# Five of the eight tiles of the second FFN computed in the attention's cycles, with the scores of four heads in one pass

## What was changed

The attention becomes 144 cycles, one chunk each. In each cycle TensorE first computes the scores of the chunk three ahead (both tiles at once, the four heads taken in turn, after a wait for the exponential two tiles behind), then the values of this chunk, then one piece of the second FFN. From cycle 60 on, windows of 18 cycles each hold one tile of the second FFN: five times a first product (w1) and a second product (w3) in separate cycles, four cycles with second-layer products, and one cycle each for the attention's output projection, the transpose, the router and the gates' transpose of the next tile. All these pieces share one psum bank (psX), so VectorE copies each w1 product to SBUF before the w3 product may be written. In these tiles silu is made from ScalarE's tanh and one more VectorE product; the norm and one of the two copies of the transposed tile go from ScalarE to VectorE. The values' sums now have one bank instead of two, so the chunks are put in another order and the halves of a round are copied out one after the other. Tiles 5, 6 and 7 are computed behind the attention as a straight list. The gates, hidden and gated buffers of the second FFN get places of their own, since the probabilities hold the former ones. The transfers of SyncE, and the masks and gatings of GpSimd, are put into the same cycles.

The core of the diff:

```diff
-AHEAD = 6
-BEFORE = ATT_TILES - RING
+AHEAD = 3
 TOP = 5
 STACK_IN = 16 * 9
 CHUNKS_OF = [
     [(0, 0, 512, 0)],
-    [(0, 512, 512, 0)],
     [(1, 128, 384, 0), (3, 384, 128, 384)],
     [(2, 256, 256, 0), (6, 768, 256, 256)],
+    [(0, 512, 512, 0)],
     [(1, 512, 512, 0)],
     [(2, 512, 512, 0)],
     [(3, 512, 512, 0)],
     [(4, 512, 512, 0)],
     [(5, 640, 384, 0), (7, 896, 128, 384)],
 ]
+CYCLES = len(CHUNKS_OF)
 DIAGONAL = {c: [at for kb, q, n, at in parts if q == 128 * kb] for c, parts in enumerate(CHUNKS_OF)
             if any(q == 128 * kb for kb, q, n, at in parts)}
 MASKED = 2 * len(DIAGONAL)
-HALF_DONE = 3
-SUMMED_AFTER = {2 * c + 7: c for c in range(len(CHUNKS_OF))}
+HALF_DONE = 2
+WINDOW = 2 * CYCLES
+FIRST = 60
+BESIDE = 5
+FIRST_UP = {0: 0, 2: 1, 5: 2, 7: 3, 10: 4}
+SECOND_UP = {1: 0, 3: 1, 6: 2, 8: 3, 11: 4}
+DOWN = {13: (0, 1), 14: (2,), 15: (3,), 16: (4,)}
+PROJECT, TRANSPOSE, ROUTE, GATE = 4, 9, 12, 17
+def window(g):
+    return (g - FIRST) // WINDOW, (g - FIRST) % WINDOW
...
-        psO = ps[:, 6:8, :]
+        psO, psX = ps[:, 6, :], ps[:, 7, :]
...
+            def tanh(t, c):
+                n, o = t * CHUNKS + c, (t * CHUNKS + c) % 2
+                act.wait_ge(first_copied, n + 1)
+                if counted(n - 1):
+                    act.wait_ge(u_ready, n - 1)
+                act.activation(tb[:, o, :], first_c[o], ACT.Tanh, scale=0.5).then_inc(C.silu, 1)
...
+            for w in range(2 * AHEAD + 1):
+                exponentials(w)
+            for g in range(FIRST + BESIDE * WINDOW):
+                if 2 * (g + AHEAD) + 1 < ROUNDS * ATT_TILES:
+                    exponentials(2 * (g + AHEAD) + 1)
+                behind_first(g)
+                behind_second(g)
+                if 2 * (g + AHEAD) + 2 < ROUNDS * ATT_TILES:
+                    exponentials(2 * (g + AHEAD) + 2)
+                behind_third(g)
...
+            def copy_first(t, c):
+                n, o = t * CHUNKS + c, (t * CHUNKS + c) % 2
+                dve.wait_ge(first_up, n + 1)
+                if counted(n - 1):
+                    dve.wait_ge(C.silu, n - 1)
+                dve.tensor_copy(first_c[o], psX).then_inc(first_copied, 1)
+            def hidden_beside(t, c):
+                n, o = t * CHUNKS + c, (t * CHUNKS + c) % 2
+                dve.wait_ge(C.silu, n + 1)
+                dve.scalar_tensor_tensor(out=first_c[o], in0=tb[:, o, :], scalar=1.0, in1=first_c[o],
+                                         op0=ALU.add, op1=ALU.mult).then_inc(u_ready, 1)
+                dve.wait_ge(u_ready, n + 1)
+                dve.wait_ge(C.up, n + 1)
+                if c < ROUTED:
+                    if counted(t):
+                        dve.wait_ge(C.gated, (t - 1) * ROUTED + (c + 1))
+                    dst = C.hb[:, c, :]
+                else:
+                    if counted(t):
+                        dve.wait_ge(C.down, t * CHUNKS)
+                    dst = C.hg[:, c, :]
+                dve.scalar_tensor_tensor(out=dst, in0=first_c[o], scalar=0.25 if c < ROUTED else 0.5, in1=psX,
+                                         op0=ALU.mult, op1=ALU.mult).then_inc(C.h, 1)
...
-            def scores(w, k, p, tile):
-                c, u = tile // 2, tile % 2
-                pe.wait_ge(exp_done, w + 1)
-                for kb, q, n, at in widened(CHUNKS_OF[c]):
+            def chunk_scores(q):
+                n, p, w = q // CYCLES, q // CYCLES % 2, 2 * q
+                if q % CYCLES == 0:
+                    pe.wait_ge(att_in[p], (n // 2 + 1) * STACK_IN)
+                pe.wait_ge(exp_done, w + 2)
+                for kb, at_q, n_q, at in widened(CHUNKS_OF[q % CYCLES]):
                     for h in range(2):
-                        rows = slice(32 * (2 * u + h), 32 * (2 * u + h) + 32)
-                        ins = pe.matmul(psS[k % RING][:, h * TILE + at:h * TILE + at + n],
-                                        kst[rows, p, kb * P:(kb + 1) * P], qst[rows, p, q:q + n], start=True, stop=True)
-                ins.then_inc(s_ready, 1)
-            def values(base, n, p, c):
+                        for u in range(2):
+                            rows = slice(32 * (2 * u + h), 32 * (2 * u + h) + 32)
+                            ins = pe.matmul(psS[(w + u) % RING][:, h * TILE + at:h * TILE + at + n_q],
+                                            kst[rows, p, kb * P:(kb + 1) * P], qst[rows, p, at_q:at_q + n_q],
+                                            start=True, stop=True)
+                ins.then_inc(s_ready, 2)
+            def weighted(q, half, last):
+                for kb, at_q, w, at in CHUNKS_OF[q % CYCLES]:
+                    if at_q // TILE != half:
+                        continue
+                    for g in range(4):
+                        x, k = (g % 2) * TILE + at, 2 * q + g // 2
+                        at_o = at_q - half * TILE
+                        ins = pe.matmul(psO[32 * g:32 * g + 32, at_o:at_o + w], vv[:, q // CYCLES % 2, kb, g, :],
+                                        pr[:, k % PROBS, x:x + w], start=(kb == 0), stop=last and kb in (2, 7))
+                return ins
+            def values(g):
+                n, c = g // CYCLES, g % CYCLES
                 if c in DIAGONAL:
                     pe.wait_ge(masked, n * MASKED + 2 * (list(DIAGONAL).index(c) + 1))
                 else:
-                    pe.wait_ge(exp_done, base + (2 * c + 2 + RING))
+                    pe.wait_ge(exp_done, 2 * g + 2 + RING)
                 if c == 0:
-                    pe.wait_ge(v_in[p], (n - p + 2) * 8)
-                if c < 2:
-                    pe.wait_ge(o_copied, 2 * n + 1 + c)
-                for kb, q, w, at in CHUNKS_OF[c]:
-                    h = q // TILE
-                    for g in range(4):
-                        x = (g % 2) * TILE + at
-                        ins = pe.matmul(psO[32 * g:32 * g + 32, h, q - h * TILE:q - h * TILE + w], vv[:, p, kb, g, :],
-                                        pr[:, (2 * c + g // 2) % PROBS, x:x + w], start=(kb == 0),
-                                        stop=((c, kb) in ((HALF_DONE, 2), (len(CHUNKS_OF) - 1, 7))))
-                    if c == HALF_DONE and h == 0:
-                        ins.then_inc(half_summed, 1)
-                ins.then_inc(probs_free, 2)
-            def round_of(base, n, p, more, i):
-                for k in range(AHEAD, ATT_TILES + AHEAD):
-                    if k == BEFORE and not more:
-                        pe.wait_ge(exp_done, base + (k + 1))
-                        attention(0, psA[0])
-                        if k in SUMMED_AFTER:
-                            values(base, n, p, SUMMED_AFTER[k])
-                        pe.wait_ge(x2_ready, 1)
-                        scores(base + k, k, p, k)
-                        continue
-                    if k < ATT_TILES:
-                        scores(base + k, k, p, k)
-                    elif more:
-                        if k == ATT_TILES:
-                            pe.wait_ge(att_in[1 - p], (i + p) * STACK_IN + STACK_IN)
-                        scores(base + k, k, 1 - p, k - ATT_TILES)
-                    if k in SUMMED_AFTER:
-                        values(base, n, p, SUMMED_AFTER[k])
-            pe.wait_ge(att_in[0], STACK_IN)
-            for k in range(AHEAD):
-                scores(k, k, 0, k)
-            for i in range(ROUNDS // 2 - 1):
-                for u in range(2):
-                    round_of(i * (2 * ATT_TILES) + u * ATT_TILES, i * 2 + u, u, True, i)
-            round_of((ROUNDS - 2) * ATT_TILES, ROUNDS - 2, 0, True, ROUNDS // 2 - 1)
-            round_of((ROUNDS - 1) * ATT_TILES, ROUNDS - 1, 1, False, ROUNDS // 2 - 1)
-            def step_c(t, m, p, there):
-                if there(0):
-                    up(C, t, p, 0)
-                if there(-1):
-                    down(C, t - 1, 2)
-                if there(0) and not there(-1):
-                    gates_trans(C, 0)
-                if there(0):
-                    up(C, t, p, 1)
-                if there(1):
-                    x_trans(C, t + 1)
-                if there(2) and there(1) and not there(0):
-                    pe.wait_ge(o_copied, 2 * ROUNDS + 2)
-                    attention(1, psK[:, 0, :])
-                if there(-1):
-                    down(C, t - 1, 3)
-                    down(C, t - 1, 4)
-                if there(1):
-                    logits(C, t + 1)
-                if there(0):
-                    up(C, t, p, 2)
-                if there(2) and there(0):
-                    attention(t + 2, psK[:, 0, :])
-                if there(0):
-                    up(C, t, p, 3)
-                    down(C, t, 0)
-                    up(C, t, p, 4)
-                    down(C, t, 1)
-                if there(1) and there(0):
-                    gates_trans(C, t + 1)
-            tile_steps(step_c)
+                    pe.wait_ge(v_in[n % 2], (n // 2 + 1) * 16)
+                    if counted(n):
```

(223 more changed lines are left out.)

255 lines of the change are left out of this document (118 added, 137 removed).

## The computation

```python
def ffn(x):        # 8 experts of 128 -> 64 -> 128, the best 2 per token; 2 shared experts always
    logits = x @ router_w + router_b
    gates = softmax(the two highest logits of each token, -inf elsewhere)
    expert = lambda w1, w3, w2: (silu(x @ w1) * (x @ w3)) @ w2
    return sum_e gates[:, e] * expert(routed e) + sum_s expert(shared s)

def attention(x):  # 16 heads of 8, n = 1024, batch 4; q and k rotated by per-head angles
    q, k, v = split(x @ w_qkv)
    attn = softmax(where(causal, rotate(q) @ rotate(k).T / sqrt(8), -inf))
    return (attn @ v) @ w_o

x = x + 0.5 * ffn(layernorm(x))            # x is [4, 1024, 128]
x = x + attention(layernorm(x))
x = x + 0.5 * ffn(layernorm(x))
```

## Where the time went without the edit

| | |
|---|---|
| time, median of 3 runs | 608.91 us (606.86 to 614.02) |
| the profiled execution: its own time, its span | 610.12 us, 608.4 us |
| TensorE matmul busy | 539.1 us, 89% of the span |
| ScalarE busy | 405.4 us, 67% |
| GpSimd busy | 296.5 us, 49% |
| VectorE busy | 232.0 us, 38% |

### Profiler output for the unedited kernel

One profiled execution on the slowest core, in us unless ns is written; L12 is line 12 of the kernel. 1 busy time (PEld: TensorE's weight loads), 2 busy tenths in 40 slices (PEclk: granted clock), 3 DMA queues, 4 the chain that ended last, 5 costly groups with the idle time before them and its releaser, 6 DMA issues.

```text
span 608.4 us, 10884 instructions
## 1 busy us (share of the span) xinstructions
PE 539.1 (89%) x3890; PEld 331.3 (54%) x3890; DVE 232.0 (38%) x706; ACT 405.4 (67%) x619; POOL 296.5 (49%) x453
## 2 busy tenths in 40 slices
PE   2679999988765899999999999999998698998895
PEld 2467878877653333333333333333334587777785
DVE  5749888857445000001000010001003465655451
ACT  3446545454341999999999999999996444443321
POOL 6475977868561233333333333333344255555433
PEclk9989999999996699999999999999999699999898
DMA  8332666657579233333333332333411444444342
GB/s 231 78 67 47 195 168 187 200 185 207 148 223 351 79 99 98 99 96 79 85 99 92 87 90 81 98 102 102 117 29 44 109 119 122 116 115 114 76 98 51
DMA packets 43337, 72.78 MB, mean 120 GB/s; under 512 B 8208, under 2 KB 16272, under 8 KB 43280
## 3 DMA queue, kind: packets, MB, share of 16 engines
q1 hardware_dynamic: 41552, 68.92, 41.1%
q10 hardware_dynamic: 1728, 3.15, 1.6%
HBM read 45.83 MB, written 26.21 MB: 118 GB/s over the span
## 4 chain that ended last, share of the span: by engine, by line
PE 50%; DMA 17%; POOL 14%; issue 10%; SPq 4%; DVE 3%; ACT 2%; ACTq 0%; POOLq 0%; DVEq 0%
PE ps L1431 23%; PE ps L1412 19%; DMA pr<-g_d 9%; POOL pr L591 6%; PE ps L1286 4%; DMA g_d<-gT 4%; POOL rl L624 2%; DMA qs_d<-rh 2%; POOL rot L615 2%; DMA ks_d<-rl 1%; SPq L342 1%; SPq L370 1%; POOL rstd L569 1%; PE ps L1235 1%; PE ps L1234 1%
## 5 line engine op out<-in xcount | busy, mean ns | idle before, releaser
L874 ACT ACTIVATE pr<-ps 128x1024 f32<-128x1024 f32 x288 | 264.4, 1527 | 2.3 <-PE ps L1412 2.3
L700 POOL TENSOR_SCALAR_AFFINE_SELECT pr<-pr 128x256 f32<-128x256 f32 (+1 forms) x224 | 95.6, 441 | 164.3 <-ACT pr L874 157.5
L1431 PE MATMUL ps<-pr,vv 128*32 128x512 f32 (+3 forms) x1536 | 155.2, 500 | 1.4 <-POOL pr L700 1.4
L1412 PE MATMUL ps<-qst,kst 32*128 32x512 f32 (+2 forms) x768 | 131.3, 431 | 6.9 <-ACT pr L874 4.5
L1412 PEld LDWEIGHTS ps<-qst,kst 32*128 32x128 f32 x768 | 64.2, 187 | 124.7 <-ACT pr L874 92.3
L1286 PE MATMUL ps<-w,pr 128*128 128x128 f32 x640 | 86.1, 283 | 31.6 <-POOL pr L591 31.6
L772 ACT ACTIVATE tu<-ps 128x512 f32<-128x512 f32 x80 | 47.4, 593 | 85.4 <-PE ps L1239 84.5
L1286 PEld LDWEIGHTS ps<-w,pr 128*128 128x128 f32 x640 | 81.2, 197 | 40.5 <-issue 27.3
L591 POOL TENSOR_TENSOR pr<-pr 128x512 f32<-128x512 f32 x64 | 82.1, 1298 | 42.0 <-issue 21.1
L981 DVE SCALAR_TENSOR_TENSOR pr<-tu,ps 128x512 f32<-128x512 f32 x80 | 54.8, 686 | 74.2 <-ACT tu L772 74.1
L1174 DVE COPY half<-ps 128x512 f32<-128x512 f32 x16 | 11.1, 692 | 138.7 <-PE ps L1431 138.7
(11 more groups left out here) (131 smaller groups left out, 588.5 us busy)
## 6 DMA issues: line engine op xcount, KB each, us to landing
pr<-g_d SPq DMA_DIRECT2D x32, 512.0 KB, 6.6
v_d<-vst SPq DMA_DIRECT2D x32, 256.0 KB, 3.3
vv<-v_d SPq DMA_DIRECT2D x16, 512.0 KB, 3.3
qst<-qs_d SPq DMA_DIRECT2D x64, 96.0 KB
kst<-ks_d SPq DMA_DIRECT2D x64, 96.0 KB
qs_d<-rh SPq DMA_DIRECT2D x16, 256.0 KB, 3.5
ks_d<-rh SPq DMA_DIRECT2D x16, 256.0 KB, 3.7
qs_d<-rl SPq DMA_DIRECT2D x8, 256.0 KB, 2.9
```

Source lines behind the costliest of these rows:

```text
L700: ins = pool.affine_select(out=blocks, in_=blocks, compare_op=ALU.is_ge, fill=0.0, base=0, pattern=[[0, blocks.shape[1]], [1, P]], channel ...
L874: act.activation(pr[:, k % PROBS, :], psS[k % RING], ACT.Exp, scale=SCALE).then_inc(exp_done, 1)
L1412: ins = pe.matmul(psS[k % RING][:, h * TILE + at:h * TILE + at + n], kst[rows, p, kb * P:(kb + 1) * P], qst[rows, p, q:q + n], start=True, ...
L1431: ins = pe.matmul(psO[32 * g:32 * g + 32, h, q - h * TILE:q - h * TILE + w], vv[:, p, kb, g, :], pr[:, (2 * c + g // 2) % PROBS, x:x + w], ...
```

## Timing with the edit

Slower: a run takes 11.7% more time than it did.

The changed kernel takes 680.43 us in the median of 4 runs (678.39 to 681.1), the kernel before 607.88 us beside it: ratio 1.117 (95% interval 1.109 to 1.125), slower by 73 us where I forecast 25 us faster. The profiled execution took 680.34 us with a span of 678.6 us.

The account below looks back on a forecast made before the run. ScalarE was to bound the first 60 attention cycles and TensorE the 84 beside the FFN: 609 + 45 (windows) - 73 (behind the attention) = 581 us, plus 3 us for psum waits, gave 584 us, range 560 to 610 us.

Parts of the forecast that it names:

- The step that failed: At window edges: waits on the one psum bank add 3 us to the sum of 581 us.
- the 84 cycles beside the FFN: Attention cycles that take five tiles of the second FFN: about 200 us where they cost 155 us, +45 us.
- The first 60 cycles: Attention cycles ahead of the windows: they stay bound by ScalarE, with no time added.
- That TensorE becomes the limit of the windows: In the 84 cycles TensorE becomes the limit; a window takes 43 us against 33 us.
- the ten heavy cycles: Window cycles with a piece of three fp32r products: about 2.6 to 2.8 us each with their waits.
- the eight light ones: The other cycles of each window, without a piece of three fp32r products: 2.0 us each.
- Three fp32r products: One piece of the second FFN in a heavy cycle: 3 x 0.41 = 1.2 us on TensorE.
- The values of a chunk: TensorE's values in each attention cycle, apart from scores: 0.85 to 0.95 us.
- a second-layer chunk: Second-layer piece of four matmuls in a window: about 0.5 us (40.9 us / 78).
- the scores of four heads run at once: TensorE's scores in the attention: about 0.45 us if four heads run at once where two did.
- The side I had named: Heavy cycles: TensorE, VectorE and ScalarE alternate, windows take 51 us, kernel 620 us; chance of slower by over 1% 0.11.
- The stretch behind the attention: Three tiles at 17 us plus the last batch's chain: about 65 us in place of 138 us, -73 us.

## Looking back

### Why the prediction was wrong

**The main cause.** The change is slower because TensorE, which became the limiting engine in the windows, waits in its program order for loads and stores that SyncE issues behind a megabyte of broadcast gates, and for VectorE's copies of the value sums. The loads are those of the heads: the attention's sums, which come back from DRAM for the output projection. From 290 us to the end of the attention TensorE was idle for 59 us, 31 us of it at the attention's output projection (five stalls of up to 8 us) and 19 us for the copies; then its matmuls ran partly at 1.2 GHz. With the heads' loads issued ahead of the gates the kernel took 636.5 us instead of 680.4 us, with the copies put ahead of VectorE's other work 653.7 us, with both 628.8 us, and with both and the gates cut from 1 MB to 32 KB 602.0 us. That is 78 us off, against the 73 us that the change had cost. In the stretch from 290 us to the end of the attention it is 73 us: 52 us of idle time (59.1 less 7.5) and 21 us of matmul time (241.9 less 220.5), the latter at a granted clock of 1.00 instead of 0.89.

**The step that failed** is "I add 3 us for waits on the one psum bank at window edges". It holds the only waits that the sum had beside "2.6 to 2.8 us with its waits", and they were looked for at the psum bank. No transfer was costed in the windows. The page of the kernel before had the number, 6.6 us in the median from issue to landing for the broadcast of the gates:

```profile
pr<-g_d SPq DMA_DIRECT2D x32, 512.0 KB, 6.6
```

In the change it is followed in the same queue by the store, the nine stack loads, the heads and the sums. In the stall that began at 391.7 us TensorE needed the heads 11.1 us after the store of the gates. They were issued 8.5 us after it, GpSimd could begin its product on them 8.0 us later, and that product took 1.3 us. It was the distance in the program that had to be checked against this sum.

**Where the 96 us between forecast and result lie.** Counted in TensorE's program, the 84 cycles beside the FFN took 276 us (321 to 597 us) where 200 us and the 3 us for waits were forecast: 73 us. The first 60 cycles took 124 us, where they would have taken 114 us at the forecast's count (the kernel before spent 269 us on the attention, less the 155 us put on 84 cycles): 10 us. What is behind the 84 cycles took 82 us in place of 141 us, 59 us less where 73 us less were forecast: 14 us.

**What held.** That TensorE becomes the limit of the windows: with the loads and the copies put ahead and the gates cut to 32 KB, it was busy for 220.5 of 228 us, the 84 cycles took 205 us (318 to 523 us), and a window took 44.0 us; the forecast was 200 us and 43 us. But that agreement is partly luck, since the two kinds of cycles were both missed. In the window from 372.5 to 416.5 us of that run the ten heavy cycles took 2.42 us each in the mean, where 2.6 to 2.8 us were forecast, and the eight light ones 2.48 us, where 2.0 us were. Three fp32r products were put at 3 x 0.41 = 1.2 us, but 0.41 us is the time of one of them, and they overlap: in a heavy cycle the three take about 0.9 us. The values of a chunk took 1.0 us, against 0.85 to 0.95 us, and a second-layer chunk 1.0 to 1.1 us, against 0.5 us. Both rest on a miscount: the profile has eight records for the values of 512 columns and for a second-layer chunk, and four were assumed. The 296 and the 312 records of the kernel before are 37 chunks of 1.06 us and 39 chunks of 1.05 us, not twice as many of half the time. The projection in a light cycle took 1.1 us as well. That the scores of four heads run at once: scores took 79.4 us for 768 matmuls after and 131.3 us before, 0.55 us and 0.91 us per cycle; the 0.45 us forecast holds for a chunk of one block. No run has the scores' change alone.

**The first 60 cycles** were forecast to stay bound by ScalarE, at no cost. From 195 to 322 us TensorE's scores waited 49 times for exponentials, 27 us in all, where before they waited once, for 4.5 us. ScalarE took 0.97 us per exponential there (129 in 125.5 us) instead of 0.92 us. With the copies of the sums put ahead it was 27 to 28 us too, also with the loads ahead and the small gates, so these are not its cause. Which part of the new order makes it is open.

**The side I had named** (engines alternating on the one psum bank, 620 us) had the right sign and, in the main, the wrong mechanism. The waits of TensorE's matmuls hold none for the copy of a w1 product, in the changed kernel or in any run; only its weight loads waited for it, 6.8 us from 340 to 580 us, while earlier matmuls were mostly still running. Its nearest relative is real: VectorE's program order, which put the sums' copy behind the copy of the first product and behind the moments, cost 27 us where it was changed alone.

**The clock.** The two stalls looked at in steps of 2 us took TensorE to 1.2 GHz. Behind the one that began at 391.7 us it stayed there until 13 us after work began again; behind the one that began at 333.2 us it was mostly back after 3 us and fell again in a gap of 2.5 us. With dummy matmuls in the stalls, the waits kept, the granted clock of the stretch went from 0.89 to 0.98 and the kernel from 680.4 us to 674.9 us. The dummy matmuls themselves held the projection back by some 5.5 us, most of it in the last window, where the heads were ready at 564.0 us and the dummies ran until 568.9 us. The stretch became 8 us shorter with them, so the slow clock costs about 13 us (an estimate from these rows), and the waiting is the larger part. The Trainium skill, page "TensorE: Matmul & The Clock Gate", section "HAM oscillation — how this bites in real kernels", describes such a loop, in which each tile's wait for a DMA lets the clock drop so that the tile starts at the slow rate; this trace agrees, 1.00 to 0.50 in the stall that began at 391.7 us.

**The queue.** Behind the full gates the heads landed 7.1 us after their issue (the median of six windows), and 3.8 us behind gates of 32 KB. The Trainium skill, page "DMA: Bandwidth & Descriptors", section "Queues, rings and completion order", states that SyncE owns one row of rings on the 16 DMA engines, and that each engine takes its descriptors in ring order; by that rule a small load waits for the data of the large ones ahead of it, and the two landing times agree. They would also agree with DMA engines that are simply busy with the gates' bytes, whatever the queue. No run issues the heads' loads from another engine's queue, so the two are not separated; that the gates' bytes delay them is shown, by the run with small gates.

**The stretch behind the attention** was forecast at about 65 us (three tiles at 17 us, which leaves 14 us for the chain of sums, inverses and heads). From the end of the 84 cycles it took 82 us. The chain, from VectorE's last copy of the sums (597.9 us) to the projection of tile 6 (620.1 us), took 22 us, with TensorE idle for the last 6.7 us; from there to the end it was 58.5 us, where three tiles had been put at 51 us. GpSimd's gating of tile 7 starts at 667.6 us, 7.7 us after the issue of its broadcasts, with the last products behind it. It seems that "three tiles at 17 us" took a pipeline's rate for what was mostly its latency. No run tests this: none changes the transfers of tiles 6 and 7, and counted from the last exponential it stayed between 81 and 89 us in all of them.

### What to carry to other kernels

When work is moved beside a stage that ran without pause, list each transfer of the moved work with its place in its queue, and compare its issue plus landing time with the distance, in time, to the first instruction that needs anything queued behind it. Here it paid to issue the loads that an in-order engine waits for ahead of a large broadcast (44 us), and to put a copy out of psum that the limiting engine waits for ahead of other work in VectorE's program (27 us). After one wait is removed, read the waits again before adding up gains: the two together gave 52 us and not 71 us, since four copies then waited for stores issued behind the gates. A forecast of an overlapped stage is checked by its parts: here the sum of a window came out within 1 us though its two kinds of cycle were off by 10% and 24%. And a filler meant to hold the clock up must be shorter than the wait that it fills, or its own time hides what it gains.

### What the runs showed of the hardware that was not expected

After two stalls of 7 us the clock came back at very different times. Behind one it stayed at 1.2 GHz for 13 us (398.5 to 411.5 us), in which TensorE had one more gap of 2.2 us; behind the other the stretch from 2.8 to 4.8 us after work began already had 0.88 of the full clock.

The same work of the stretch from 290 us to the end of the attention took 241.9 us of matmul time in the changed kernel, 227.2 us with dummy matmuls in the stalls (theirs not counted), 227.4 us with the loads ahead, and 220.5 us with all waits gone, at granted clocks of 0.89, 0.98, 0.97 and 1.00.
